# Linear attention with the nodes on the partitions, and a reordered opening and end, in a graph-network, attention and MLP layer on one core

**Profiler page.** One profiled execution on the slowest core, in us unless ns is written; L12 is line 12 of the kernel. 1 busy time (PEld: TensorE's weight loads), 2 busy tenths in 40 slices (PEclk: granted clock), 3 DMA queues, 4 the chain that ended last, 5 costly groups with the idle time before them and its releaser, 6 DMA issues.

```text
span 654.2 us, 8383 instructions
## 1 busy us (share of the span) xinstructions
PE 607.8 (93%) x2828; PEld 467.5 (71%) x2830; DVE 512.6 (78%) x854; ACT 278.8 (43%) x440; POOL 223.3 (34%) x179
## 2 busy tenths in 40 slices
PE   3999999999999999999999998999999869999853
PEld 2888888888888887888878884778876226888521
DVE  7778952477979898699699778758768897658886
ACT  3335324343445334664544455554423755420311
POOL 3000030374757575357277352216000000123430
PEclk9999999999999999999999989899989989999985
DMA  8862572799999999879799886559791040995614
GB/s 322 323 188 93 202 259 80 275 383 410 412 413 411 415 391 417 326 240 401 296 336 405 324 310 232 192 179 289 265 378 44 18 129 17 324 270 158 172 54 129
DMA packets 44334, 171.43 MB, mean 262 GB/s; under 512 B 5508, under 2 KB 5892, under 8 KB 37124
## 3 DMA queue, kind: packets, MB, share of 16 engines
q1 hardware_dynamic: 19440, 86.19, 35.0%
q0 software_dynamic: 21744, 79.90, 34.0%
q10 hardware_dynamic: 3108, 4.81, 2.4%
HBM read 154.08 MB, written 16.80 MB: 261 GB/s over the span
## 4 chain that ended last, share of the span: by engine, by line
PE 55%; DVE 17%; issue 12%; DMA 9%; ACT 4%; POOL 1%; DVEq 1%; ACTq 0%; SPq 0%; POOLq 0%
PE bank_low L1636 14%; PE bank_low L1638 14%; PE bank_low L1637 14%; DMA w_raw<-in_wt 5%; DVE w_lo L1014 3%; DVE gathered_rows L1193 2%; ACT w_hi L713 2%; DVE running_min L1214 2%; DVE hot_src L1383 2%; PE bank_high L1815 1%; DMA gathered_dst<-edge_tables,dst_row 1%; PE bank_high L1816 1%; DVE gathered_rows L1199 1%; PE bank_high L1636 1%; PE bank_high L1637 1%
## 5 line engine op out<-in xcount | busy, mean ns | idle before, releaser
L1636 PE MATMUL bank_low<-w_hi,xT_hi 128*128 128x512 f32 x484 | 193.2, 399 | 2.5 <-DVE xT_lo L1023 2.5
L1638 PE MATMUL bank_low<-w_hi,xT_lo 128*128 128x512 f32 x484 | 190.3, 393 | 0.0
L1637 PE MATMUL bank_low<-w_lo,xT_hi 128*128 128x512 f32 x484 | 190.0, 393 | 0.0
L626 POOL DMA_INDIRECT gathered_rows<-edge_tables,src_row x68 | 99.2, 1459 | 162.5 <-DVE gathered_rows L1199 118.2
L713 ACT ACTIVATE w_hi<-w_raw 128x2048 fp32r<-128x2048 f32 x49 | 93.9, 1916 | 120.3 <-PE bank_low L1638 66.7
L1014 DVE TENSOR_TENSOR w_lo<-w_raw,w_hi 128x2048 fp32r<-128x2048 f32 x49 | 112.0, 2288 | 32.0 <-ACT w_hi L713 31.7
L1636 PEld LDWEIGHTS bank_low<-w_hi,xT_hi 128*128 128x128 f32 x484 | 91.9, 190 | 22.8 <-issue 3.6
L1638 PEld LDWEIGHTS bank_low<-w_hi,xT_lo 128*128 128x128 f32 x484 | 91.8, 190 | 19.7
L1637 PEld LDWEIGHTS bank_low<-w_lo,xT_hi 128*128 128x128 f32 x484 | 92.1, 190 | 18.7
L626 POOL DMA_INDIRECT gathered_dst<-edge_tables,dst_row x68 | 83.1, 1222 | 20.7 <-issue 20.7
L1193 DVE TENSOR_TENSOR gathered_rows<-gathered_rows,gathered_dst 128x1024 f32<-128x1024 f32 x68 | 82.9, 1219 | 6.0 <-DMA gathered_dst<-edge_tables,dst_row 6.0
(11 more groups left out here) (302 smaller groups left out, 896.3 us busy)
## 6 DMA issues: line engine op xcount, KB each, us to landing
w_raw<-in_wt SPq DMA_DIRECT2D x54, 1024.0 KB, 7.9
edge_tables<-stage SPq DMA_DIRECT2D x32, 256.0 KB, 6.4
bias_bc<-in_bias_rows ACTq DMA_DIRECT2D x16, 256.0 KB, 7.8
x_in<-in_x SPq DMA_DIRECT2D x4, 512.0 KB, 9.3
xn_scratch<-xn SPq DMA_DIRECT2D x4, 512.0 KB, 6.6
node_top<-stage SPq DMA_DIRECT2D x8, 256.0 KB, 2.2
mix_out<-stage SPq DMA_DIRECT2D x8, 256.0 KB, 6.2
xn_raw<-xn_scratch SPq DMA_DIRECT2D x4, 512.0 KB, 10.0
```

The lines of the kernel that those rows point to most:

```text
L626: pool.indirect_dma_start(dest, None, table_d[0:nodes, :], bass.IndirectOffsetOnAxis(ap=index[:, t:t + 1].bitcast(U32), axis=0), compute_o ...
L1636: pe.matmul(dest, lh, rh, start=start and i == 0, stop=False, skip_group_check=True)
L1637: pe.matmul(dest, lh, rl, start=False, stop=False, skip_group_check=True)
L1638: last = pe.matmul(dest, ll, rh, start=False, stop=last_one, skip_group_check=True)
```

**Old kernel.**

| what | before |
| --- | --- |
| time of the profiled execution | 655.98 us |
| its span | 654.2 us |
| PE busy | 607.8 us, 93% |
| DVE busy | 512.6 us, 78% |
| ACT busy | 278.8 us, 43% |
| PE busy from 40 to 320 us | 279.39 of 280.00 us |
| from 380 to 440 us: PE, DVE, ACT busy | 57.32, 41.98, 34.52 of 60.00 us |
| from 500 to 530 us: PE, DVE, ACT busy | 24.55, 25.27, 16.70 of 30.00 us |
| one-hot high parts on ACT (L833), 70 in all | 23.6 us, mean 399 ns |
| from 620 to 640 us: PE, DVE busy | 11.12, 17.14 of 20.00 us |

**Reference program.**

```python
q = elu(q) + 1; k = elu(k) + 1                      # 16 heads of 64, 512 nodes
kv  = einsum('bhnd,bhne->bhde', k, v)
out = einsum('bhnd,bhde->bhne', q, kv)
z   = 1.0 / (einsum('bhnd,bhd->bhn', q, k.sum(axis=2)) + 1e-08)
out = (out * z[..., None]) @ w_proj + b_proj
```

**Change tried.** The attention is computed as a product with q as the stationary operand, so that the nodes lie on the partitions. The right operand of a head pair has 130 columns: 128 of kv and two of key sums. One reciprocal gives the denominators, a multiply scales the sums into q's buffer, and transposes turn the result back. Three more parts: TensorE's first row block is reordered and 14 products of zeros run ahead of it; 8 of 17 groups of one-hot remainders move from DVE to ACT; and in the MLP the order of the last steps, the rounding of the last row block (from ACT to DVE), the copies of the turned operand (in two halves) and the stores (in halves) change, with 16 products of zeros before the last two output products. The table of edge tiles is redistributed.

```diff
-        def den8(a):            # 32 products of 8 columns for both halves
-        def turn_den(a):        # 8 transposes of the inverses
-            pe.matmul(bank[4 + j % 2][:, :], kvb[:, n, :], qT[a][:, j, :], start=True, stop=True)
-            pe.matmul(bank[6 + j % 2][:, :], sel8[64:128, j, :], rz_hl[64:128, :], start=True, stop=True).then_inc(att_psum, 1)
+        def outer(a, s):
...
+            for m in (2 * s, 2 * s + 1):
                 for j in range(4):
+                    at = j % 2 * (CW // 2)
+                    last = pe.matmul(bank[4 + 2 * (m % 2) + j // 2][:, at:at + P + 2], qT[a][:, j, m * P:(m + 1) * P], kvb[a][:, j, :], start=True, stop=True)
+                last.then_inc(att_psum, 1)
+        def turn(a):
+            pe.wait_ge(o_scaled, 4 * a + 4)
+            for j in range(4):
+                for m in range(MT):
+                    last = pe.transpose(bank[4 + j][:, m * P:(m + 1) * P], qT[a][:, j, m * P:(m + 1) * P], ident[:, :])
+                last.then_inc(oT_psum, 1)
+        def scale(a, s):        # VectorE
...
+            step(dve.tensor_scalar(z_nodes[:, :].rearrange("p (n g) -> p n g", g=2), pairs[:, :, P:P + 2], 1e-8, None, ALU.add))
+            step(dve.reciprocal(z_nodes[:, :], z_nodes[:, :]))
+            for t in range(2):
...
+                                  ALU.mult).then_inc(o_scaled, 1)
-                    act.activation(kvb[r, 4 * a + 2 * b:4 * a + 2 * b + 2, r], pv[r, :, r], ACT.Copy).then_inc(kvb_done, 1)
+                    act.activation(kvb[a][r, 2 * b:2 * b + 2, r], pv[r, :, r], ACT.Copy).then_inc(kvb_done, 1)
...
+        for _ in range(WARM):   # 14, ahead of the first transposes
+            pe.matmul(bank[3][:, :], zeros[:, :], iota[:, :], start=True, stop=True)
+        def first_row(h):       # all high by high products first, then the others
...
+LO_ON_ACT = (1, 2, 5, 7, 9, 12, 13, 15)
+            act.activation(hot_lo[:, t % HOT, :], at, ACT.Copy, scale=ex_lo[:, t:t + 1]).then_inc(hot_lo_there, 1)
...
-            if g in (10, 13):
-                lo_half(HN1, int(g == 13))
+            if g == 16:
+                lo_half(HN1, 1)          # half 0 now before the one-hot stage
...
         finish_rows(3)
+        hidden(2)
+        norm_hidden(2)
         norm_in(3)
-        hidden(2)
         quantise_in(3)
-        norm_hidden(2)
-        round_in(3)
         quantise_hidden(2)
         hidden(3)
+        mlp_out(1)
         norm_hidden(3)
-        mlp_out(1)
         quantise_hidden(3)
...
         up(3)
+        for _ in range(FILL):   # 16
+            pe.matmul(bank[0][:, :], zeros[:, :], iota[:, :], start=True, stop=True)
         down(2)
         down(3)
...
-TILES = {...HN0: (1, 1), ON0: (1, 0), PR0: (1, 3), PR1: (2, 4)}
+TILES = {...HN0: (1, 1), ON0: (2, 1), PR0: (1, 6), PR1: (0, 3)}
```

More of the change, by code:

```diff
@@ L80 @@
 HEAD = 4
+FILL = 16
+WARM = 14
 ORDER = [1, 2, 3, 0]
-POWERS = [(ORDER[j], r) for j, r in ((0, "r1"), (1, "r1"), (0, "r3"), (2, "r1"), (1, "r3"), (3, "r1"), (2, "r3"), (3, "r3"))]
+POWERS = [(ORDER[j], r) for j, r in ((0, "r1"), (1, "r1"), (0, "r3"), (2, "r1"), (1, "r3"), (2, "r3"), (3, "r1"), (3, "r3"))]
 UPS = [0, 0, 1, 2]
 DOWNS = [2, 3, 4, 4]
[L91 to L97, removed]
+USES = [("k", a, j) for a in range(2) for j in range(4)] + [("q", a, j) for a in range(2) for j in range(4)]
+OUTER_AT = {(Q1, 0, 3): (0, 0), (Q1, 1, 1): (0, 1), (ON0, 1, 0): (1, 0), (ON0, 1, 1): (1, 1)}
+SCALE_AT = {(Q1, 1): "k0", (Q1, 4): "a0", (HN0, 2): "b0 k1", (ON0, 1): "l0", (ON0, 2): "a1", (PR0, 0): "b1", (PR0, 2): "l1"}
+TURNED_AT = {(HN0, 0): 0, (ON0, 1): 1}
+TURN_AT = {(HN0, 1, 0): 0, (PR0, 0, 0): 1}
+KV_AT = {(K1, 0, 2): 0, (Q0, 0, 2): 1}
 MAX_AT = (PR1, 1, 2)
[L99 to L102, removed]
+LOOKUP_AT = {(PR1, 1, 3): (0, 6), (ON1, 0, 0): (6, 13), (ON1, 0, 2): (13, 19)}
+A_AT = {(ON1, 1, 1): (0, 6), (ON1, 1, 2): (6, 11)}
+A_LATER = 11
+HOT_BEFORE = {(ON1, 0): (0, 9), (ON1, 1): (9, 13)}
 MASKS = 8
 HOT = 16
+LO_ON_ACT = (1, 2, 5, 7, 9, 12, 13, 15)
 SOURCES = 12
@@ L224, in build @@
     bb2_bc = sb("bb2_bc", [P, H], F32, at_kv + 5120)
-    at_braw = region(2048)
-    sel8 = sb("sel8", [P, 4, P], F32R, at_braw)
+    at_braw = region(2080)
+    kvb = [sb(f"kvb{a}", [P, 4, P + 2], F32, (at_kv + 4096, at_braw)[a]) for a in range(2)]
     q2 = [sb(f"q2_{m}", [P, H], BF16, at_braw + 512 * m) for m in range(MT)]
@@ L261, in build @@
     den = sb("den", [P, NB], F32)
-    z_nodes = sb("z_nodes", [P, 8 * MT], F32)
+    z_nodes = sb("z_nodes", [P, 16], F32)
     rden = sb("rden", [P, NB], F32)
@@ L343, in build @@
     ks_done = sem("ks_done")
[L344 to L347, removed]
     att_psum = sem("att_psum")
-    zb_copied = sem("zb_copied")
+    o_scaled = sem("o_scaled")
+    oT_psum = sem("oT_psum")
     oT_hi_done = sem("oT_hi_done")
@@ L370, in build @@
     hot_lo_done = sem("hot_lo_done")
+    hot_lo_there = sem("hot_lo_there")
     hot_used = sem("hot_used")
@@ L486, in build, with wait_remainders @@
     block = block_cm.__enter__()
+    def wait_remainders(engine, g):
+        if g in LO_ON_ACT:
+            engine.wait_ge(hot_lo_there, GROUP * (LO_ON_ACT.index(g) + 1))
+        else:
+            engine.wait_ge(hot_lo_done, g + 1 - sum(n < g for n in LO_ON_ACT))
     @block.sync
@@ L566, in _ @@
         for j, m in enumerate(ORDER):
-            sp.wait_ge(o_done, 2 * (j + 1))
-            sp.dma_start(out[m], hbuf[:, m, :]).then_inc(out_stored, 16)
-        sp.wait_ge(out_stored, 16 * MT)
+            for c in range(2):
+                col = slice(c * CW, (c + 1) * CW)
+                sp.wait_ge(o_done, 2 * j + c + 1)
+                sp.dma_start(out[m, :, col], hbuf[:, m, col]).then_inc(out_stored, 16)
+        sp.wait_ge(out_stored, 32 * MT)
     @block.gpsimd
@@ L595, in _ @@
         pool.wait_ge(consts_ready, 4)
[L596 to L603, removed]
         for m in range(MT):
@@ L780, in copy_kv, with turned @@
                     r = slice(64 * g, 64 * g + 64)
-                    act.activation(kvb[r, 4 * a + 2 * b:4 * a + 2 * b + 2, r], pv[r, :, r], ACT.Copy).then_inc(kvb_done, 1)
[L783 to L790, removed]
+                    act.activation(kvb[a][r, 2 * b:2 * b + 2, r], pv[r, :, r], ACT.Copy).then_inc(kvb_done, 1)
+        def turned(a):
+            for j in range(4):
+                act.wait_ge(oT_psum, 4 * a + j + 1)
+                act.activation(oT_hi[4 * a + j][:, :], bank[4 + j][:, :], ACT.Copy).then_inc(oT_hi_done, 1)
         def copy_dst():
@@ L814, in exponents, with remainder_here @@
             act.activation(ex[:, :], ex[:, :], ACT.Exp).then_inc(ex_done, 1)
+        def remainder_here(t):
+            n = LO_ON_ACT.index(t // GROUP)
+            if t % GROUP == 0 and t >= HOT:
+                act.wait_ge(hot_used, t + GROUP - HOT)
+            at = hot_dst[:, t // GROUP % 2, t % GROUP * P:(t % GROUP + 1) * P]
+            act.activation(hot_lo[:, t % HOT, :], at, ACT.Copy, scale=ex_lo[:, t:t + 1]).then_inc(hot_lo_there, 1)
         def hot_tiles(first, end):
@@ L833, in hot_tiles @@
                 act.activation(hi, at, ACT.Copy, scale=ex_hi[:, t:t + 1]).then_inc(hot_done, 1)
+                if t // GROUP in LO_ON_ACT:
+                    remainder_here(t)
         for c in range(BON0):
@@ L837, in _ @@
                 split_feat(0)
-            if c == ON0:
-                for j in range(2, 4):
-                    attend(0, j)
+            if (c, -1) in TURNED_AT:
+                turned(TURNED_AT[c, -1])
             if c < ON1:
@@ L892, in _ @@
                 seed(c, i)
[L893 to L896, removed]
+                if (c, i) in TURNED_AT:
+                    turned(TURNED_AT[c, i])
         act.wait_ge(hot_T_used, T_GATHERED // GROUP + 2)
@@ L900, in _ @@
             hot_tiles(t, t + 1)
-            if t == HOT_BEFORE[ON1, 1][1] + 11:
+            if t == HOT_BEFORE[ON1, 1][1] + 12:
                 hi_half(HN1, 1)
@@ L923, in copy_qT @@
         def copy_qT(j):
-            act.wait_ge(qT_psum, j + 1)
-            act.activation(q8T[ORDER[j]][:, :, :].rearrange("p k h -> p (k h)"), bank[4][:, :].bitcast(BF16), ACT.Copy).then_inc(qT_done, 1)
+            for g in range(2):
+                act.wait_ge(qT_psum, 2 * j + g + 1)
+                act.activation(q8T[ORDER[j]][:, 4 * g:4 * g + 4, :].rearrange("p k h -> p (k h)"),
+                               bank[4 + g][:, :].bitcast(BF16)[:, 0:CW], ACT.Copy).then_inc(qT_done, 1)
         def gelu(j):
@@ L946, in _ @@
         copy_qT(1)
+        scale_rows(2)
         gelu(1)
-        scale_rows(2)
         copy_q2T(0)
@@ L951, in _ @@
         gelu(2)
-        scale_rows(3)
         copy_q2T(1)
@@ L1259, in _ @@
         load_blocks()
-        dve.wait_ge(consts_ready, 5)
+        dve.wait_ge(consts_ready, 4)
         split_feat(0)
@@ L1275, in spread_ks @@
                 for g in range(2):
[L1276 to L1299, removed]
+                    r = slice(64 * g, 64 * g + 64)
@@ new lines, in spread_ks @@
```

(162 more changed lines are left out.)

13 lines of the change are left out of this document (3 added, 10 removed).

**Effect.** Change in run time: -2.7%.

The kernel after takes 640.12 us (median of 4 runs, 637.05 to 643.98) against 656.56 us before (4 runs, 653.77 to 661.09): a ratio of 0.9732, 95% interval 0.9674 to 0.979.

What follows compares the result with a forecast made beforehand. TensorE was taken to bound the kernel where the attention lies, VectorE to be the chain in the one-hot stage. Savings of 8 + 2 + 2 = 12 us off 658.2 gave 646 us, range 637 to 653 us.

Steps and rivals of the forecast that it cites:

- main mechanism: Attention on TensorE: 130-column products and transposes replace the old work; difference about 9 us, counted as 8 us.
- four terms: Savings counted: attention 8 us, opening 2 us, one-hot stage 2 us, and the end a wash.
- the old form: Old attention on TensorE: 21 us in all, perhaps 3 us of it overlapped; with its waits about 20 us.
- The new form: New attention on TensorE: 32 products of 130 columns about 7.5 us, 32 transposes 3.5 us.
- The one-hot stage: VectorE is the chain; eight groups without remainders save 3.7 us, but ScalarE comes close to full: counted 2 us.
- its way to be slower: VectorE or ScalarE delays weight parts and edge tiles, TensorE waits, and the end loses 3 us: 665 us; chance 0.03.
- The opening: First products ran at half speed some 3 us; zero products and high by high products first should give 2 us.
- The end: A wash: norm about 1.5 us later and possibly slow zero products, against half stores and halved copies.

**Why the time fell, and where the forecast was right and wrong.**

The forecast was 646 us, range 637 to 653, faster by over 1%; measured were 640.1 us, ratio 0.9732. Its direction and its main mechanism were right; three of its four terms had the wrong size, and one loss was not in it.

**The main cause is the attention's work on TensorE:** the four chunks Q1, HN0, ON0 and PR0, into which it is woven, took 77.1 us instead of 92.2. The forecast took some 20 us for the old form (21 us of busy time less 3 us for overlap, and its waits), 11 us for the new one, and counted 8 us. The new form was sized well: 32 products of 130 columns took 7.8 us and 32 transposes 3.8 us, and over the plain products of these chunks (those of the weights themselves, 65.4 us) the attention costs 11.7 us. The failed step is the old form's size: it cost 26.9 us. Its waits were 2.7 us, as the forecast had read them. But its instructions took 19.9 us from start to start, so that the overlap was 1 to 2 us and not 3. And two things had no term: the clock fell to half twice in these chunks before (3.4 us each, at 378 and 416 us; the window has a mean of 0.96) and not after (1.00), which made 3.0 us, and plain products next to the attention's pieces lost 1.3 us (1.1 us with the new form). With the old attention put back into the new kernel the stretch Q1 to PR0 grew from 77.1 to 93.2 us and the kernel took 654.4 us. With the new attention alone in the old kernel that stretch fell from 92.2 to 79.1 us, but the kernel took 650.4 us, a ratio of 0.9859: with the old table the last edge tiles came too late, TensorE waited 3.4 us for them, and the next chunk, PR1, grew by 4.7 us. With the new attention and the new table's three tiles in PR1 instead of six this wait was at most 1.2 us. So the new table probably belongs to the gain, but no run changed it alone.

**The one-hot stage** was to give 2 us, by remainders moved from VectorE to ScalarE. The stretch that holds it gave 9.7 us. The remainders were sized about right: back on VectorE they made the stretch 3.0 us longer than in the kernel after, and 0.9 us longer than the longest of the three other profiles with the same stage. The failed step is that the forecast looked at one group of the stage and not at where the message products stand between the rows of chunk ON1. Before, VectorE idled 4.4 us for ScalarE's one-hot parts, because ScalarE waited 4.8 us for ON1's last row, which TensorE had put behind message products. Placed a row later, they let the row end first. With the old places, of these products and of the lookups and first one-hot tiles around them, the stretch was 7.4 us longer, with a wait of 5.9 us, and the kernel took 647.0 us. TensorE's clock was also lower in this stretch before (mean 0.92, after 1.00); no run separates what that cost.

**The loss that the forecast did not price** is in chunk V0, +7.4 us. The forecast named VectorE's delays as its way to be slower, but set them in the attention and the one-hot stage. The new table puts four edge tiles into the second half of chunk K0, ahead of VectorE's addition to k; ScalarE's part of k waits for that, the seeding of a bank waits for ScalarE, and TensorE waited 5.4 us. During this wait the clock fell to half, for 6.8 us, and the first 4.4 us of products behind the wait ran at that clock. In five profiles with these four tiles V0 took 27.4 to 29.5 us. With two of the four moved behind the addition V0 took 22.1 us, as before, and the kernel 634.6 us (median of five runs).

**The opening** was to give 2 us and gave 1.2: the first products start 2.9 us sooner and at full clock, but TensorE then waits 1.9 us for VectorE's remainder of the turned rows, which starts no sooner. It was not run by itself; over all profiles the second chunk began at 39.6 and 39.8 us with the old opening and at 38.0 to 38.9 us with the new one.

**The end** was called a wash and lost 1.8 us. The forecast set two costs against what half stores and halved copies should give; on balance the end was slower, 78.1 us or more in every profile with the new one against 76.9 and 77.8 us. One cost is the products of zeros: without them the end took 78.13 us instead of 78.75, but with them it took 78.1 to 80.8 us over five profiles, so their cost is not shown. The other, the last row's norm standing behind another row's hidden norm, is read from the trace and was not run by itself. How the 1.8 us divide stays open.

The terms counted were 8 + 2 + 2 + 0 = 12 us; in the profiled executions they were 15.1 + 1.2 + 9.7 - 1.8 = 24.2 us, less 7.4 in V0, and 2.2 us elsewhere: 19.0 us. The large misses ran against each other, and it is partly luck that the range held. What stays open is the kernel after's own spread, 637.05 to 643.98 us: only an execution of 637.06 us was profiled.

**What to carry to other kernels.**

Cost a stage as its length less the plain work in it, not as the sum of its own instructions' busy times: the waits, the gaps and the half-clock spells are then counted too. Compare such a length over several executions before giving a difference a cause: a chunk with the same code took 23.5 us in one profile and 27.6 us in another. When one engine does its work in a fixed order, look at what every piece placed early holds back further on; edge tiles ahead of a small addition cost 7.4 us, about half of what a rewritten attention had won. And when a bottleneck engine gets shorter, move the deadlines of the others with it, or it waits for them at the next meeting point.

**What the runs showed of the hardware.**

The clock can fall while TensorE is never recorded idle. The kernel before, TensorE's timeline: 16 products of 8 columns, which leave 32 records, and a little later each product takes about twice as long; the records show no wait between them.

```profile
410.92 3.63 PE L1861 MATMUL bank_high<-ks,qT 128*128 128x8 f32 x32
...
415.44 0.41 PE L1637 MATMUL bank_low<-w_lo,xT_hi 128*128 128x512 f32 x1
415.66 0.61 PE L1638 MATMUL bank_low<-w_hi,xT_lo 128*128 128x512 f32 x1
416.07 0.63 PE L1636 MATMUL bank_low<-w_hi,xT_hi 128*128 128x512 f32 x1
```

At full clock the starts are 0.23 us apart, from 416.07 us on 0.43 us: the lower of the two levels, 1.2 instead of 2.4 GHz. The same happened at the same place with the old attention in the new kernel (from 415.9 us for 3.4 us), and nowhere in these chunks with the new one. The other group of these products, in chunk Q1, was followed by a fall in the kernel before (at 378.1 us, 0.4 us after its end) and by none with the old attention in the new kernel. The Trainium skill, "TensorE: Matmul & The Clock Gate", section "HAM oscillation — how this bites in real kernels", puts the falls of the clock down to idle time of TensorE between bursts of products. The fall in V0 of the kernel after agrees with that: it came during a wait of 5.4 us. The fall shown here had no recorded wait ahead of it, and very short products instead. That the short products caused it is likely, as three of four groups were followed by a fall, but was not tried by itself.
